# Adding scatters into the output in place of a table of expert rows and a last stage; the two late networks run between slots and experts

### What does this kernel compute?

```python
x = x + attn(layernorm(x))                       # pre-norm, causal softmax, residual inside as well
y = layernorm(x)
shared = silu_and_mul(y @ shared_gate_up_w.T) @ shared_down_w.T
shared = shared * sigmoid(y @ shared_gate_w.T)
probs = softmax(y @ gate_w.T)                    # 8 experts
routing_weights, selected_experts = top_k(probs, 2)
combined = 0
for e in range(8):
    w_e = where(selected_experts == e, routing_weights, 0).sum(-1)
    combined += w_e[:, None] * (silu_and_mul(y @ w13[e].T) @ w2[e].T)
x = x + shared + combined
```

### Which lines change?

Expert rows no longer go to a table: each block's scatter adds its rows to `out` in memory (`compute_op=ALU.add`), and rows past the last token are dropped by a bound on the index. The shared sums are stored to `out` before the first of these scatters. A token's two rows belong to different experts, so a scatter at an expert's border waits until the blocks before it have landed; a table `tab_w`, made with the block table, holds 16 for such a block and 0 for the others, and GpSimd loads it block by block. The ring of block outputs `eo` has 4 tiles in place of 6, and each tile's semaphore is first raised by a small scatter into `first_tab` at the start of the kernel. The last stage is gone. The networks of pairs 0, 15 and 1 run one after the other between the last slot and the experts, all in the ring of two PSUM banks that the slots use; `yT` and the sums of pairs 0 and 1 are loaded back for them.

```diff
-EO = 6
+EO = 4
@@ GpSimd, at the start
+            for u in range(EO):
+                pool.indirect_dma_start(
+                    out=first_tab, out_offset=bass.IndirectOffsetOnAxis(ap=idtab[:, u, 0, 0:1], axis=0),
+                    in_=half[:, 0:2], in_offset=None).then_inc(sem(f"landed{u}"), 16)
             pool.wait_ge(sem("dconst_done"), 1)
             x_pow(0, -1, 1)
...
@@ GpSimd, one expert block
-            def scatter_block(n, u):
-
+            def scatter_block(n, u, i, before=None):
+
+                known = isinstance(n, int)
+                turn = pool.value_load(tab_w[0:1, ds(n, 1)], min_val=0, max_val=16)
                 wait(pool, "eo_done", n + 1)
-
-                wait(pool, "idle_done", n + NP)
-                pool.tensor_tensor(idle[:, :], half[:, 0:2], half[:, 0:2], ALU.add).then_inc(sem("idle_done"), 1)
+                for k in range(1, EO):
+                    if not known or n >= k:
+                        v = (u - k) % EO
+                        landed = i * (RING // EO * 16) + (u - k) // EO * 16 + 16
+                        pool.wait_ge(sem(f"landed{v}"), turn + landed)
+                settle(before)
                 pool.indirect_dma_start(
-                    out=exp_tab,
+                    out=out,
                     out_offset=bass.IndirectOffsetOnAxis(ap=rows[:, u, :].bitcast(i32)[:, D:D + 1], axis=0),
-                    in_=eo[:, u % EO, :], in_offset=None).then_inc(sem(f"scattered{u}"), 16)
+                    in_=eo[:, u % EO, :], in_offset=None, bounds_check=T - 1, oob_is_err=False, compute_op=ALU.add
+                ).then_inc(sem(f"landed{u % EO}"), 16)
...
+            settled = [0]
+            def settle(before=None):
+                wait(pool, "idle_done", settled[0] if before is None else before)
+                pool.tensor_tensor(idle[:, :], half[:, 0:2], half[:, 0:2], ALU.add).then_inc(sem("idle_done"), 1)
+                settled[0] += 1
@@ VectorE, the block's output
-                    o, turn = (r - EO) % RING, i + (r >= EO)
-                    wait(dve, f"scattered{o}", turn * 16)
+                    if not known or n - 2 >= EO:
+                        dve.wait_ge(sem(f"landed{r % EO}"), i * (RING // EO * 16) + r // EO * 16 + 16)
                     ts(eo[:, r % EO, :], banks[6 + r % 2][:, 0:D], rows[:, r, :].bitcast(f32)[:, D + 1:D + 2], None, ALU.mult
                        ).then_inc(sem("eo_done"), 1)
@@ the networks' tiles
-            ring = 4 if late else 2
-            n = (UNITS * f + u) % ring
...
+            n = (UNITS * f + u) % 2
+            self.th, self.h32, self.g = th[:, n, :], h32[:, n, :], g_banks[n]
+            self.yT = yT_mid if f in (SOON - 1, NP - 1) else yT
...
+    def pair_of(f):
+        return f + LATE if f < SOON - 1 else (0, NP - 1, 1)[f - SOON + 1]
@@ TensorE between the slots and the experts (the other engines have the same order)
-            slot(B, 0, last=True)
+            def last_networks():
+                f = SOON - 1
+                unit(f, 0)
+                down(f - 1, 0)
+                down(f - 1, 1)
+                prefix(B, 0)
+                unit(f, 1)
+                transpose_y(B, 0)
+                unit(f, 2)
+                logits(B, 0, last=True)
+                unit(f, 3)
+                transpose_logits(B, 0)
+                unit(f, 4)
+                unit(f, 5)
+                f = SOON
+                unit(f, 0)
+                down(f - 1, 0)
+                down(f - 1, 1)
+                for u in (1, 2, 3):
+                    unit(f, u)
+                prefix(B, 1)
+                pe.matmul(s_banks[0][:, 0:NE], ones[:, :], cum[:, (NP - 1) % 2, 2, :], start=True, stop=True
+                          ).then_inc(sem("count_done"), 1)
+                unit(f, 4)
+                unit(f, 5)
+                f = SOON + 1
+                unit(f, 0)
+                down(f - 1, 0)
+                down(f - 1, 1)
+                for u in (1, 2, 3):
+                    unit(f, u)
+                pe.wait_ge(sem("blocks_done"), 1)
+                for i, c in enumerate((0, 3, 4)):
+                    ins = pe.transpose(s_banks[0][0:1, (i + 1) * P:(i + 2) * P], tw[:, c:c + 1], identf[:, :])
+                ins.then_inc(sem("table_tp"), 1)
+                unit(f, 4)
+                unit(f, 5)
+            last_networks()
...
-            down(SOON - 1, 0)
-            down(SOON - 1, 1)
             pe.wait_ge(sem("table_done"), 1)
             experts = [*experts_of(0, RING)]
             rows_T(0, 0, 0)
+            down(NP - 1, 0)
             rows_T(1, 1, 0)
-            pe.wait_ge(sem("xs_done"), 2 * SOON)
+            down(NP - 1, 1)
@@ the last stage, on TensorE (VectorE, GpSimd, ScalarE and the DMA queue lose theirs too)
-            for f in range(SOON, NP):
-                for u in range(2 if f == SOON else 0, UNITS):
-                    unit(f, u)
-            for f in range(SOON, NP):
-                down(f, 0)
-                down(f, 1)
-            def sum_parts(n, i):
...
-            for i, n in enumerate(n for n in range(NP) if ORDER[n] in ON_PE):
-                sum_parts(n, i)
```

More of the change, by code:

```diff
@@ L258, in __init__ @@
         def __init__(self, f, u=0):
-            late = f >= SOON
-            ring = 4 if late else 2
-            n = (UNITS * f + u) % ring
[L262 to L267, removed]
+            n = (UNITS * f + u) % 2
+            self.th, self.h32, self.g = th[:, n, :], h32[:, n, :], g_banks[n]
+            self.yT = yT_mid if f in (SOON - 1, NP - 1) else yT
+            self.hT = hT
+            self.f = f
+            self.before = UNITS * f + u - 1
             units, rest = divmod(self.before, UNITS)
             self.lo_before = (UNITS - 1) * units + min(rest, UNITS - 1)
-            self.lo_on_dve = min(3, max(0, self.before - UNITS * (SOON - 1) - 2)) if f >= SOON - 1 else 0
-            self.lo_before -= self.lo_on_dve
         def down(self, t):
-            if self.late:
-                return banks[2 + self.f % 2][:, t * D:(t + 1) * D]
-            return down_out((self.f + LATE + 2) % SLOTS, t)
+            return down_out((self.f + LATE + 2) % SLOTS if self.f < SOON - 1 else 0, t)
+    def pair_of(f):
+        return f + LATE if f < SOON - 1 else (0, NP - 1, 1)[f - SOON + 1]
     def q_out(q):
@@ L282, in prefix_out @@
     def prefix_out(b, j):
[L284 to L297, removed]
+        return (t_banks[0] if b == B else g_banks[1])[:, 0:2 * NE]
     chunks = []
@@ L445, in load_rows @@
                 r = sp.value_load(tab_r[0:1, ds(n, 1)], min_val=0, max_val=NE * ROWS + (SPARE - NE - 1) * P)
-                wait(sp, f"scattered{u}", i * 16)
+                if not isinstance(n, int) or n >= RING:
+                    sp.wait_ge(sem(f"landed{u % EO}"), i * (RING // EO * 16) + (u // EO - RING // EO + 1) * 16 + 16)
                 sp.dma_start(rows[:, u, :].bitcast(i32), row_tab[ds(r, P), :]).then_inc(sem(f"rows_loaded{u}"), 16)
@@ L451, in _ @@
                 load_rows(u, u, 0)
[L452 to L473, removed]
+            store_out(SOON + 1)
             with sp.Fori(1, TURNS - 1) as i:
@@ L476, in _ @@
                     load_rows(i * RING + u, u, i)
-                    if u == 3 or u == 7:
-                        load_acc(sp.snap(i * 2 + (u // 4 + 2)))
             for n in range(RING * (TURNS - 1), NBLK):
                 load_rows(n, n % RING, TURNS - 1)
[L481 to L519, removed]
+            for par in (0, 1):
+                sp.wait_ge(sem(f"xs_stored{par}"), 16 * (NP // 2 - par))
+            sp.wait_ge(sem("out_stored"), 16 * (LATE + 1))
+            for u in range(EO):
+                sp.wait_ge(sem(f"landed{u}"), 16 * len(range(u, NBLK, EO)) + 16)
         @block.tensor
@@ L550, in down @@
                 at = Unit(f)
-                wait(pe, "hlo_done", (UNITS - 1) * (f + 1) - (3 if f >= SOON - 1 else 0))
-                if f == SOON - 1:
-                    wait(pe, "hlo_end", 3)
+                wait(pe, "hlo_done", (UNITS - 1) * (f + 1))
                 wait(pe, "hlast_done", f + 1)
[L555 to L559, removed]
+                s = f + LATE + 2
+                wait(pe, "pTlo_done", chunks_before(s // SLOTS, s % SLOTS, 0) if s < NP else chunks_before(B, 0, 0))
+                if s % SLOTS < 2 or s >= NP:
+                    wait(pe, "xs_done", 2 * f)
                 dst = at.down(t)
@@ L572, in transpose_y @@
                 p = b * SLOTS + j - 1
-                wait(pe, "h_done", UNITS * (p - LATE) - 1)
+                dst = Y16
+                if p == NP - 1:
+                    dst = s_banks[1].bitcast(f16)
+                    wait(pe, "pexp_done", 2 * NP)
+                else:
+                    wait(pe, "h_done", UNITS * (p - LATE) - 1)
                 wait(pe, "y16lo_done", p + 1)
@@ L606, in transpose_p, with logits @@
                     ins.then_inc(sem("pT_tp"), 1)
-            def logits(b, j, last):
```

(193 more changed lines are left out.)

205 lines of the change are left out of this document (75 added, 130 removed).

### What does the profiler show before the change?

One profiled execution on the slowest core, in us unless ns is written; L12 is line 12 of the kernel. 1 busy time (PEld: TensorE's weight loads), 2 busy tenths in 40 slices (PEclk: granted clock), 3 DMA queues, 4 the chain that ended last, 5 costly groups with the idle time before them and its releaser, 6 DMA issues. The chain is left out here.

```text
span 637.6 us, 14898 instructions
## 1 busy us (share of the span) xinstructions
PE 568.3 (89%) x4450; PEld 528.8 (83%) x4450; DVE 508.3 (80%) x1721; ACT 297.2 (47%) x708; POOL 303.0 (48%) x426
## 2 busy tenths in 40 slices
PE   5667789889999989999988999974999999999987
PEld 4547679889999888899988999964899999999983
DVE  4768768888887879887888988666788888888795
ACT  2343345553555455444455454434455555555421
POOL 3322334545535455354454553445355555555632
PEclk9889789999999999999999999997999999999989
DMA  5215530202201112111020011234675545544399
GB/s 184 58 32 156 164 104 18 90 20 72 67 21 48 32 59 90 34 36 51 18 67 19 34 51 30 80 109 116 185 218 161 153 140 162 157 143 149 115 381 347
DMA packets 45909, 66.49 MB, mean 104 GB/s; under 512 B 6192, under 2 KB 33200, under 8 KB 45712
## 3 DMA queue, kind: packets, MB, share of 16 engines
q1 hardware_dynamic: 39360, 47.83, 24.8%
q0 software_dynamic: 6480, 17.77, 7.7%
HBM read 36.27 MB, written 30.37 MB: 105 GB/s over the span
## 5 line engine op out<-in xcount | busy, mean ns | idle before, releaser
L237 PE MATMUL bank<-yT,wG 128*128 128x256 f32 x924 | 119.9, 283 | 11.8 <-DVE h L1382 11.7
L237 PEld LDWEIGHTS bank<-yT,wG 128*128 128x128 f32 x924 | 112.2, 188 | 14.3 <-issue 13.8
L1875 POOL DMA_INDIRECT exp_tab<-eo,rows x71 | 69.9, 985 | 26.4 <-issue 20.7
L237 PE MATMUL probsT<-wE,rT 128*128 x426 | 79.9, 323 | 0.7 <-DVE x L1286 0.7
L1774 POOL DMA_INDIRECT row_tab<-y,di x64 | 62.8, 981 | 17.3 <-issue 17.2
L237 PEld LDWEIGHTS probsT<-wE,rT 128*128 128x128 f32 x426 | 67.2, 188 | 0.8 <-issue 0.8
L1760 POOL TENSOR_TENSOR hT<-h,hT 128x256 fp32r<-128x256 f32 x67 | 49.5, 744 | 36.2 <-ACT hT L997 35.8
L997 ACT ACTIVATE hT<-h 128x256 fp32r<-128x256 f32 x84 | 35.0, 417 | 58.3 <-DVE h L1382 58.2
L237 PE MATMUL scores<-xT,qT 128*128 128x512 f32 (+2 forms) x288 | 60.7, 356 | 0.0
L237 PE MATMUL probsT<-wS,hT 128*128 128x256 f32 x420 | 57.4, 290 | 3.7 <-DVE hT L1388 1.9
L237 PE MATMUL bank<-vp,pT 128*128 128x256 f32 x432 | 59.2, 289 | 0.6 <-DVE pT L1224 0.6
(11 more groups left out here) (220 smaller groups left out, 1261.6 us busy)
## 6 DMA issues: line engine op xcount, KB each, us to landing
rows<-row_tab SPq DMA_DIRECT2D x71, 129.0 KB, 2.1
cx<-exp_tab SPq DMA_DIRECT2D x32, 256.0 KB, 5.5
x_in<-x SPq DMA_DIRECT2D x16, 256.0 KB, 3.5
xs_tab<-x SPq DMA_DIRECT2D x16, 256.0 KB, 2.2
acc<-xs_tab SPq DMA_DIRECT2D x16, 256.0 KB
out<-acc SPq DMA_DIRECT2D x16, 256.0 KB, 4.6
stage<-w SPq DMA_DIRECT2D x8, 352.0 KB, 3.4
stage<-wgu SPq DMA_DIRECT2D x4, 352.0 KB, 4.8
```

The costliest lines, as they stand in the source:

```text
L237: ins = pe.matmul(dst, lhs(a), rhs(b), start=first and n == 0, stop=last and n == 2)
L1875: pool.indirect_dma_start(out=exp_tab, out_offset=bass.IndirectOffsetOnAxis(ap=rows[:, u, :].bitcast(i32)[:, D:D + 1], axis=0), in_=eo[:, ...
```

### How long did it take before?

| | |
|---|---|
| median of 3 runs | 640.21 us (637.73 to 641.84) |
| the profiled execution's own time | 639.37 us |
| its span on the core | 637.6 us |
| busy: TensorE, VectorE, GpSimd, ScalarE | 568.3, 508.3, 303.0, 297.2 us |
| instructions | 14898 |
| moved by DMA | 66.49 MB, 104 GB/s in the mean |
| HBM read, written | 36.27 MB, 30.37 MB |

### Faster or slower?

Change in run time: +2.6%.

| | before | after |
|---|---|---|
| median | 639.63 us (637.73 to 641.84, 4 runs) | 656.59 us (654.0 to 658.21, 4 runs) |
| ratio of after to before | | 1.026, 95% interval 1.021 to 1.031 |
| profiled execution, its own time | 639.37 us | 655.6 us |
| its span | 637.6 us | 653.9 us |
| busy: TensorE, VectorE, GpSimd, ScalarE | 568.3, 508.3, 303.0, 297.2 us | 570.3, 484.6, 347.7, 295.4 us |

The kernel became 2.6% slower, though it moves a quarter fewer bytes. The page's 40 slices, now of 16.3 us each, show where: GpSimd, mostly at 5 tenths in the expert stage before, is at 7 to 9.

A forecast was written before the change was run, and what follows sets the result against it. TensorE was taken to set the pace where the change acts. Last stage -32 us, middle +15 and start +2 summed to -15 us, giving 624 us, between 609 and 656, with a chance of 0.58 for faster by over 1%.

The forecast's parts named there:

- From the path go some 32 us: End of the kernel: removing the last stage, 39 us from last scatter to end, takes some 32 us from the path.
- The start is delayed by some 2 us: Kernel start: four small scatters ahead of the first GpSimd power delay it by some 2 us.
- The middle grows by 15 us, to 48, the routing chain's idle time being filled: Between last slot and first expert product: three networks and a down product need some 43 us of TensorE; middle 48 us.
- GpSimd's expert stage is open, with nothing in the sum: Expert stage: scatter 0.985 us, plus a register load and three waits per block, and landing waits at seven borders; left open.
- The strongest way to be slower is register loads and slower adding writes that make GpSimd the bound at 2.5 us a block, near 660 us: Expert stage: GpSimd bound at about 2.5 us a block costs 35 us; chance 0.30 for slower by over 1% overall.

### Why was the prediction wrong?

The main cause of the slowdown: the last stage's 32 us were saved, but two of the prices were far higher than forecast, 27.0 us in the middle (the stretch between the last slot and the first expert product, which now holds three networks) in place of 15, and 16.4 us between the first and the last scatter of the expert stage in place of nothing. The second decides the sign. It comes from the border waits, in which GpSimd, at each place where one expert's blocks end, waits until the scatters before it have landed. With these waits alone taken away, by giving each token's second expert row an output row of its own, the kernel took 638.2 us, 0.4% less than the kernel before (641.2 us, timed beside it), instead of 656.6, and first to last scatter took 140.9 us instead of 158.0.

- "From the path go some 32 us": right. The last scatter to the end of the span took 39.0 us before and 7.0 after.
- "The start is delayed by some 2 us": right in size. The four small scatters take 0.97 to 1.16 us each, end at 8.4 us on GpSimd, and the middle begins 1.9 us later.
- "The middle grows by 15 us, to 48, the routing chain's idle time being filled": the first failed step. It grew by 27.0 us to 60.5. TensorE was busy for 48.05 us there, with stretches at reduced clock, against 43 forecast: 5 of the 12 us that were missed. The rest is idle time that wasn't filled: TensorE idled for 12.4 us (33.54 less 21.17 busy) in the middle before, with one network, and 12.5 us after, with three, where the forecast left 5. The step took TensorE as the bound. With two thirds of the networks' split products left out, some 25 us of matmuls, TensorE was busy for 17.0 us less, but the middle fell by only 7.6 us, to 52.9. With the routing run early, and then with the table's transposes late as well, it stayed at 60.55 and 60.25 us. VectorE runs its routing steps between the networks' products in one order, and TensorE waits either at the routing's product or at a bank that VectorE hasn't freed. Which chain of the other engines sets the 60 us is not shown, and whether more banks would have shortened it wasn't tried.
- "GpSimd's expert stage is open, with nothing in the sum": the other failed step. The likeliest case had the expert stage unchanged at 2.02 us a block. The scatter's length was taken over from plain writes, 0.985 us, and the adding one takes 1.56. That still fits the 2.02 us of a block, and between the borders the pace is 1.96 us. But it leaves 0.06 us per block, and the eight border waits (the forecast counted seven), which make a step of 4.55 us in place of 1.96, are never caught up: 62 x 1.96 + 8 x 4.55 = 158 us. With plain writes GpSimd has 0.6 us to spare per block, and the same borders cost nothing between first and last scatter.
- "The strongest way to be slower is register loads and slower adding writes that make GpSimd the bound at 2.5 us a block, near 660 us": that its time was close to the measured 656.6 is luck. It put 35 us on the expert stage, which lost 16.4, and left the middle at 15 us, which grew by 27.0. Its account was in part right: GpSimd became the bound and the adding writes made it so. But away from the borders the pace was 1.96 us a block, not 2.5, and the register load and the waits for earlier scatters cost nothing visible there, since they run under the scatter before. With plain writes, and the same loads, waits and bound, the scatter takes 0.999 us, and first to last scatter 139.8 us, no longer than before the change. Taking the bound on the index away left it at 1.563 us. What lengthens the scatter is the adding form.
- The ring of four tiles in place of six did no harm by itself: without border waits VectorE waited 1.6 us for it in the whole stage, with them 32.9 us.
- Left out of the sum: 3.0 us ahead of the first scatter. It waits until the last shared sums are stored. By the chain of waits in the trace their store stands behind twelve row loads in the DMA queue's program (469.98 to 482.97), is issued at 483.02 and lands 4.09 us later, while the first block's output is ready at 484.5 (the addition ahead of its scatter starts at 488.17). No run moved that store.

The border waits can't simply be dropped: the Trainium skill, "DMA: Bandwidth & Descriptors", section "Rules for kernel authors", says that an accumulating DMA reads its destination and writes it later, that a write of the same bytes in between is lost, and that one waits for the earlier DMA's semaphore. No run here shows a lost addition; what the runs show is the price of that wait, a step of 4.55 us in place of 1.96.

### What carries over to other kernels?

Before a transfer's form is changed, ask how much of its period the issuing engine has left: a wait that comes once in a while is free on an engine that has time to catch up, and is paid almost in full on one that is nearly busy, though neither its busy share (125.4 of 158.0 us here) nor the pace between the waits shows it. Work that is moved into another stage's idle time need not fill it: here the moved networks also needed the engine that the stage waited for, and the idle time was the same behind the move. So ask which engine made the idle time and whether the moved work needs it too, and not only for the sum of one engine's work. A last stage that is saved is worth its length on the path, and so was it here, but its work must be priced again where it goes.

### What did the runs show of the hardware?

- An indirect scatter of 128 rows of 1 KB occupies GpSimd for 0.985 to 0.999 us when it writes and for 1.56 us when it adds; the bound on the index made no difference (1.562 with it, 1.563 without). Counted from its start, the adding scatter lands in 3.8 us in the median, the plain one in 3.2, a difference about as large as that of the time on GpSimd.
- A small GpSimd addition that is sent while an adding scatter runs shows 0.77 us in place of 0.18 us: it ends only behind the scatter. Its row is then no measure of its work.
- TensorE's granted clock in the middle was 0.92 in the mean, 0.69 when two thirds of the split products were left out and it idled for 21.9 of 52.9 us. The levels are 1.2 and 2.4 GHz. Behind a wait of 3.42 us that ended at 447.40 the granted clock was 0.60 to 452.36 and then 0.50, and a unit's 12 matmuls took 2.90 us; behind another of 3.42 us it was 0.51, and 15 matmuls of a down product took 3.48 us. At the full level they took 1.65 and 1.94 us.
